# Loading x a second time by columns, and adding each half's projection and depooled sum in turn

## The chip, the cores and the metric

The kernel runs on one core of one Trainium2 chip. The metric is the device time of one execution in microseconds (us). The time of before is the median of three runs. A profile is taken of one more execution, and all rows shown below are from that one.

## The reference

There are 8 sequences of 128 rows, each row 128 wide. A first block adds a projection of the normalized rows and a "depooled" sum over context rows; a second block is a mixture of 8 experts, of which each row takes two. Cut to what matters:

```python
x = x + xattn(layernorm(x), ctx, mask, W_in, b_in, g_res, g_init)
x = x + ffn(layernorm(x), Wr, Wg, Wu, Wd)

def xattn(embeds, patch_embeds, patch_lens, W_in, b_in, g_res, g_init):
    h = rmsnorm(embeds, g_res)
    h = einsum('bld,ed->ble', h, W_in) + b_in      # the projection
    h_patch = rmsnorm(patch_embeds, g_init)
    return depool(h, h_patch, patch_lens)          # decayed sum over h_patch, gathered by row, + h

def ffn(x, Wr, Wg, Wu, Wd):
    scores = softmax(x @ Wr.T)                     # 8 experts, the 2 best are kept
    ...                                            # relu(x Wg) * (x Wu), times Wd, weighted and added
```

## The kernel before

Rows of x stand on the 128 partitions, one sequence beside the other in `x_sb` (128 x 8 x 128). All work up to the router is done in two halves of four sequences, `h` = 0 and 1. Each engine has its own list of instructions, written out by hand and run in that order; semaphores join the lists. There is no planner.

The first block goes so. The layernorm and the rmsnorm are folded: the weights are centred and scaled once (`w_in_c`), so that the raw x is projected and the result is scaled by one number a row, `rstd`, afterwards. VectorE (DVE) takes the row statistics of `x_sb` (L610), and GpSimd (POOL) makes `rstd` of them, one instruction a half (L392). TensorE (PE) must have x with the features on the partitions. So it turns the four tiles of a half (`turn_x`, L875) into PSUM (`ps_x`), ScalarE (ACT) copies them to `x_t` (`copy_xt`, L460), and `project` (L886) multiplies them with `w_in_c` into `ps_g`. A float32 product of 128 x 128 is two matmul instructions in the trace, so that a half's projection is 8 of them, called passes here, and a turn is one.

Beside this runs the depooling. PE multiplies decays with a choice matrix (`mix_decays`, L879, four matmuls of 512 columns), ACT scales the result into `mix` (`scale_mix`, L470), and PE multiplies `mix` with the scaled context rows `patch` into `ps_x` (L913, again 8 passes a half; its semaphore is `depool_ps`).

DVE puts it together: `add_projection` (L612) makes `x_h` = `ps_g` x `rstd` + `x_sb` in four instructions a half and waits for `rstd_ready` and `proj_ps`; `add_depooled` (L622) makes `x1` = `x_h` + `ps_x` in one instruction a half, waits for `depool_ps` and for its own `x_h`, and then has DVE wait until `x1` is written. Before, the order on DVE is

```python
add_projection(0)
add_projection(1)
add_depooled(0)
add_depooled(1)
```

and the statistics of all of `x1` follow (L634 to L637). PE turns `x1` and multiplies it with the router's weights (L923 to L931), DVE picks two experts a row (from L647), and from there PE goes through 23 tiles of 128 rows, each with the weights of one expert. `keep_clock` (L917) are matmuls whose result nobody reads.

The queue of SyncE (SP) loads, in this order: the mask, the context in two halves, x in two halves, small constants, the bias; then it waits for `pick_ready` and loads the expert weights.

Of the kernel before, what the change touches and what calls it, by code (L numbers as in the profile page):

```python
# [7 lines left out]
ACT = mybir.ActivationFunctionType  # L8
# [10 lines left out]
D = 128  # L19
# [5 lines left out]
HALVES = 2  # L25
HB = B // HALVES
HT = HB * S
T = B * S
# [21 lines left out]
C_DESC, C_STEP, C_TILE, C_COL, C_CODE, C_BASE, C_SKIP, C_ROW, C_ALL = 0, 8, 15, 38, 166, 182, 190, 198, 199  # L50


def build(nc, x_rows, ctx_rows, mask_t, params, decays, consts, bias, w_gate_up, w_down, out):
    with ExitStack() as stack:
        def sb(name, shape, dt=F32):
            return stack.enter_context(nc.sbuf_tensor(name, shape, dt))

        def psum(name):
            return stack.enter_context(nc.psum_tensor(name, [P, 512], F32))

        def sem(name):
            return stack.enter_context(nc.semaphore(name))
# [6 lines left out]
        ps_x = [psum(f"ps_x{i}") for i in range(2)]  # L69
        ps_out = [psum(f"ps_out{i}") for i in range(2)]  # L70

        x_sb = sb("x_sb", [P, B, D])
        x_t = sb("x_t", [P, B * S])
# [113 lines left out]
        x_in = [sem(f"x_in{i}") for i in range(2)]  # L187
# [39 lines left out]
        mix_ready = sem("mix_ready")  # L227
        var_ready = sem("var_ready")
        rstd_ready = sem("rstd_ready")
        xt_ps = sem("xt_ps")  # L230
        xt_ready = sem("xt_ready")
        proj_ps = sem("proj_ps")
        xh_ready = sem("xh_ready")
        depool_ps = sem("depool_ps")
# [47 lines left out]
        def cols(h):  # L282
            return slice(h * HT, (h + 1) * HT)

        def seqs(h):
            return slice(h * HB, (h + 1) * HB)
# [4 lines left out]
        def _(sp):  # L291
# [2 lines left out]
            sp.dma_start(mask_i[:], mask_t).then_inc(mask_in, 16)  # L294
            for h in range(HALVES):
                sp.dma_start(ctx_sb[:, seqs(h), :], cv[:, seqs(h), :]).then_inc(ctx_half[h], 16)
            for h in range(HALVES):
                sp.dma_start(x_sb[:, seqs(h), :], xv[:, seqs(h), :]).then_inc(x_in[h], 16)
            sp.dma_start(con[:], consts).then_inc(con_in, 16)
# [145 lines left out]
        def _(act):  # L445
# [3 lines left out]
            def squares(h):  # L449

                act.wait_ge(ctx_half[h], 16)
                for b in range(h * HB, (h + 1) * HB):
                    nc.scalar.activation(ctx_sq[0:PL, b * CW:(b + 1) * CW], ctx_sb[0:PL, b, :], ACT.Square, accum_out=ctx_ss[:, b:b + 1]
                                         ).then_inc(ss_ready, 1)
# [2 lines left out]
            nc.scalar.activation(w_in_c[:], ps_out[1][:, 0:D], ACT.Copy).then_inc(winc_ready, 1)  # L457
            act.wait_ge(rtc_ps, 1)
            nc.scalar.activation(w_rt_c[:], ps_out[0][:, 0:E], ACT.Copy).then_inc(rtc_ready, 1)
            def copy_xt(h):  # L460
                act.wait_ge(xt_ps, h + 1)
                nc.scalar.activation(x_t[:, cols(h)], ps_x[h][:], ACT.Copy).then_inc(xt_ready, 1)

            act.wait_ge(decay_in, 16)
            nc.scalar.activation(decay_hi[:], decay[0:PL, 0:PL], ACT.Copy).then_inc(decay_ready, 1)
            squares(0)
            squares(1)
            copy_xt(0)

            def scale_mix(h):  # L470

# [6 lines left out]
                last.then_inc(mix_ready, 1)  # L478

            scale_mix(0)  # L480
            copy_xt(1)
            scale_mix(1)
            for h in range(HALVES):
                act.wait_ge(x1t_ps, h + 1)
# [65 lines left out]
        def _(dve):  # L550
# [61 lines left out]
            def add_projection(h):  # L612

                dve.wait_ge(rstd_ready, h + 1)
                dve.wait_ge(proj_ps, h + 1)
                for j in range(HB):
                    b = h * HB + j
                    last = nc.vector.scalar_tensor_tensor(x_h[:, b, :], ps_g[h][:, j * D:(j + 1) * D],  # L618
                                                          rstd[:, 0, b:b + 1], x_sb[:, b, :], ALU.mult, ALU.add)
                last.then_inc(xh_ready, 1)  # L620

            def add_depooled(h):  # L622
                dve.wait_ge(depool_ps, h + 1)
                dve.wait_ge(xh_ready, h + 1)
                nc.vector.tensor_tensor(x1[:, seqs(h), :], x_h[:, seqs(h), :],
                                        ps_x[h][:].rearrange("p (b d) -> p b d", b=HB), ALU.add
                                        ).then_inc(x1_ready, 1)
                dve.wait_ge(x1_ready, h + 1)

            add_projection(0)  # L630
            add_projection(1)
            add_depooled(0)
            add_depooled(1)
            at0 = row_stats(x1, 1, 0)  # L634
            at1 = row_stats(x1, 1, 1)
            moments(1, 0, at0)
# [217 lines left out]
        def _(pe):  # L854
            def transpose_half(src, dst, h, done):
                for j in range(HB):
                    last = nc.tensor.transpose(dst[:, j * S:(j + 1) * S], src[:, h * HB + j, :], ident[:])
                last.then_inc(done, 1)
# [13 lines left out]
                                        start=(b == 0), stop=(b == B - 1))  # L872
            last.then_inc(count_ready, 1)

            def turn_x(h):  # L875
                pe.wait_ge(x_in[h], 16)
                transpose_half(x_sb, ps_x[h], h, xt_ps)

            def mix_decays(h):  # L879
                pe.wait_ge(decay_ready, 2)  # L880
                pe.wait_ge(pick_ready, h + 1)
# [2 lines left out]
                                 ).then_inc(mix_ps, 1)  # L884

            def project(h):  # L886
                pe.wait_ge(xt_ready, h + 1)
                for j in range(HB):
                    b = h * HB + j
                    last = nc.tensor.matmul(ps_g[h][:, j * D:(j + 1) * D], x_t[:, b * S:(b + 1) * S], w_in_c[:],  # L890
                                            start=True, stop=True)
                last.then_inc(proj_ps, 1)
# [4 lines left out]
            for h in range(HALVES):  # L897
# [1 line left out]
                    last = nc.tensor.matmul(ps_out[h][0:PL, j * S:(j + 1) * S], seq_rows[:, h * HB + j, :], plug_b[:],  # L899
                                            start=True, stop=True)  # L900
                last.then_inc(plug_bc, 1)
            turn_x(0)
            mix_decays(0)
            mix_decays(1)
            turn_x(1)
            project(0)
            project(1)
            pe.wait_ge(bias_in, 16)
            for h in range(HALVES):
# [218 lines left out]
```

## Time and profile before

| what | value |
|---|---|
| median of 3 runs | 108.83 us (108.09 to 109.18) |
| the profiled execution | 108.37 us |
| its span, first to last instruction | 106.6 us |
| mean granted clock of PE over the span | 0.965 |
| busy share of the span: PE, DVE, ACT, POOL | 88%, 54%, 39%, 56% |

The profiled execution's own time is 1.77 us more than its span, and 0.46 us under the median. PE's share is a mean over two unlike stretches: up to about 29 us, where the engines hand work to each other, and from there to 96 us, where PE goes from one expert tile to the next.

### The profile page before, as it was taken

Reading aid. Unit: us, or ns where it says so; the run is one execution under the profiler, and the core shown is the slowest. Engines: PE = TensorE matmul, PEld = TensorE weight load, DVE = VectorE, ACT = ScalarE, POOL = GpSimd, SP = SyncE. Lnnn points to the kernel's source line nnn. Section 1 sums busy time; section 2 is a strip of 40 time slices with the busy share of each in tenths; the row PEclk is TensorE's granted clock in tenths of the full one; section 3 lists DMA queues with packets and bytes.
Section 4 is the critical chain, followed back from the end, with each engine's and each line's share of the span. In section 5 each row is a group of like instructions: output and inputs, shape, how many; then the busy total and the mean of one; then the engine's idle time right before and its main releaser. Section 6 shows DMA issues by size and latency. Waiting matters only on the chain.

```text
span 106.6 us, 2536 instructions
## 1 busy us (share of the span) xinstructions
PE 94.3 (88%) x842; PEld 89.0 (83%) x842; DVE 57.8 (54%) x180; ACT 42.0 (39%) x122; POOL 60.2 (56%) x75
## 2 busy tenths in 40 slices
PE   0448999989899879999999999999999999999750
PEld 0428897847799769999999999999999999999650
DVE  5677859979795213377733455532222222344891
ACT  3168642249974204332213332233333333343820
POOL 7647940184060777777777777777777333321510
PEclk9999999855899999999999999999999999999998
DMA  2891999913505354899998779987777761009105
GB/s 66 246 359 36 289 424 393 426 51 106 118 2 195 69 208 114 212 317 389 269 324 332 214 152 207 370 264 241 233 222 228 220 218 43 22 22 349 45 0 197
DMA packets 7941, 21.84 MB, mean 205 GB/s; under 512 B 1542, under 2 KB 2442, under 8 KB 7801
## 3 DMA queue, kind: packets, MB, share of 16 engines
q1 hardware_dynamic: 6009, 18.72, 50.7%
q0 software_dynamic: 1344, 2.50, 10.9%
q10 hardware_dynamic: 576, 0.46, 1.4%
q8 instruction: 7, 0.11, 0.4%
q14 instruction: 5, 0.04, 0.2%
HBM read 18.53 MB, written 3.41 MB: 206 GB/s over the span
## 4 chain that ended last, share of the span: by engine, by line
PE 60%; DMA 14%; DVE 9%; POOL 5%; ACT 4%; issue 4%; DVEq 0%; ACTq 0%; POOLq 0%
PE ps_g L993 17%; PE ps_u L1002 17%; PE ps_out L1018 15%; DMA decay<-decays 5%; PE ps_x L976 4%; DMA y_back<-y_d 3%; DMA tok<-tok_d,get_at 3%; PE ps_u L920 3%; PE ps_out L980 2%; DMA y_d<-y_sb,put_at 2%; ACT xr L534 2%; POOL ctx_rms L384 2%; POOL rstd L392 2%; DVE x_h L618 2%; DVE stats L563 2%
## 5 line engine op out<-in xcount | busy, mean ns | idle before, releaser
L425 POOL DMA_INDIRECT y_d<-y_sb,put_at x20 | 20.1, 1004 | 11.9 <-ACT y_sb L520 7.3
L418 POOL DMA_INDIRECT tok<-tok_d,get_at x21 | 21.2, 1008 | 9.4 <-issue 5.8
L993 PE MATMUL ps_g<-tok_t,w_ring 128*128 128x128 f32 x184 | 24.6, 276 | 0.8 <-DVE tok_t L669 0.8
L1018 PE MATMUL ps_out<-wd_all,hid_t 128*128 (+1 forms) x184 | 24.4, 276 | 0.5 <-ACT y_sb L520 0.5
L669 DVE COPY tok_t<-ps_out 128x128 f32<-128x128 f32 x21 | 6.1, 292 | 33.7 <-PE ps_out L980 33.7
L1002 PE MATMUL ps_u<-tok_t,w_ring 128*128 128x128 f32 x184 | 24.3, 275 | 0.0
L993 PEld LDWEIGHTS ps_g<-tok_t,w_ring 128*128 128x128 f32 x184 | 22.4, 192 | 1.3 <-DVE tok_t L669 1.1
L1018 PEld LDWEIGHTS ps_out<-wd_all,hid_t 128*128 128x128 f32 x184 | 22.4, 192 | 0.6 <-DVE hid_t L746 0.6
L1002 PEld LDWEIGHTS ps_u<-tok_t,w_ring 128*128 128x128 f32 x184 | 22.4, 192 | 0.0
L499 ACT ACTIVATE relu_g<-ps_g 128x512 f32<-128x512 f32 x23 | 13.7, 596 | 17.8 <-PE ps_g L993 17.8
L746 DVE TENSOR_TENSOR hid_t<-relu_g,ps_u 128x512 f32<-128x512 f32 x23 | 15.6, 679 | 2.9 <-PE ps_u L1002 2.9
L520 ACT ACTIVATE y_sb<-ps_out 128x128 f32<-128x128 f32 x20 | 5.5, 277 | 25.0 <-PE ps_out L1018 25.0
L980 PE MATMUL ps_out<-ident,tok 128*128 128x128 f32 x21 | 5.8, 276 | 0.3 <-DMA tok<-tok_d,get_at 0.3
L1042 PE MATMUL ps_x<-y_part,slot_token 128*128 128x128 bf16 x72 | 4.5, 219 | 1.1 <-POOL y_part L433 1.1
L1042 PEld LDWEIGHTS ps_x<-y_part,slot_token 128*128 128x128 bf16 x72 | 4.2, 98 | 1.3 <-issue 1.3
L395 POOL TENSOR_TENSOR rstd<-var_e,half_neg 128x8 f32<-128x8 f32 x1 | 1.6, 1636 | 6.4 <-DVE var_e L576 6.4
L976 PEld LDWEIGHTS ps_x<-pick_slot,xr 128*128 128x128 f32 x32 | 4.8, 231 | 0.3 <-issue 0.2
L920 PE MATMUL ps_u<-hit 120*120 120x512 bf16 x11 | 4.9, 574 | 0.0
L976 PE MATMUL ps_x<-pick_slot,xr 128*128 128x128 f32 x32 | 4.7, 311 | 0.0
L491 ACT ACTIVATE xr<-x,shift,rstd 128x128 f32<-128x128 f32 x8 | 3.2, 482 | 3.5 <-POOL shift L397 3.5
L862 PE MATMUL ps_u<-mask_f,tri 120*120 120x8 f32 x2 | 0.5, 342 | 4.1 <-DVE mask_f L587 4.1
L409 POOL TENSOR_TENSOR code_tile<-in_tile,con 128x368 f16<-128x368 bf16 x1 | 1.7, 1701 | 4.2 <-DMA tok_d<-xr 4.2
(153 smaller groups left out, 119.1 us busy)
## 6 DMA issues: line engine op xcount, KB each, us to landing
w_ring<-w_gate_up SPq DMA_DIRECT2D x23, 512.0 KB, 4.8
wd_all<-w_down SPq DMA_DIRECT2D x1, 2048.0 KB, 7.8
ctx_sb<-ctx_rows SPq DMA_DIRECT2D x2, 512.0 KB, 5.7
y_d<-zeros SPq DMA_DIRECT2D x4, 256.0 KB, 5.6
y_back<-y_d SPq DMA_DIRECT2D x2, 512.0 KB, 4.0
x_sb<-x_rows SPq DMA_DIRECT2D x2, 256.0 KB, 6.7
tok_d<-xr SPq DMA_DIRECT2D x2, 256.0 KB, 3.2
tok<-tok_d,get_at POOLq DMA_INDIRECT x21, 5.4
```

Source lines behind the costliest of these rows:

```text
L418: nc.gpsimd.indirect_dma_start(out=tok[:, j, :], out_offset=None, in_=tok_d, in_offset=bass.IndirectOffsetOnAxis(ap=get_at[:, j:j + 1], ax ...
L425: nc.gpsimd.indirect_dma_start(out=y_d, out_offset=bass.IndirectOffsetOnAxis(ap=put_at[:, j:j + 1], axis=0), in_=y_sb[:, j, :], in_offset= ...
L499: nc.scalar.activation(relu_g[:, j % 2, :], ps_g[j % 2][:], ACT.Relu).then_inc(relu_done, 1)
L669: nc.vector.tensor_copy(tok_t[:, j % 3, :], src).then_inc(tokt_ready, 1)
L746: nc.vector.tensor_tensor(hid_t[:, j % 2, :], relu_g[:, j % 2, :], ps_u[j % 2][:], ALU.mult).then_inc(hid_done, 1)
L920: nc.tensor.matmul(ps_u[1][0:PL, :], hit[:, 0, 0:PL], hit[:, 0:HB, :], start=True, stop=True)
L976: last = nc.tensor.matmul(ps_x[1][:, j * P:(j + 1) * P], xr[:, b, :], pick_slot[:, j, b, :], start=(b == 0), stop=(b == B - 1))
L980: last = nc.tensor.transpose(ps_out[0][:, 0:P], tok[:, j, :], ident[:])
L993: last = nc.tensor.matmul(ps_g[j % 2][:, c * P:(c + 1) * P], w_ring[:, j % RING, c * P:(c + 1) * P], tok_t[:, j % 3, :], start=True, stop= ...
L1002: last = nc.tensor.matmul(ps_u[j % 2][:, c * P:(c + 1) * P], w_ring[:, j % RING, F + c * P:F + (c + 1) * P], tok_t[:, j % 3, :], start=Tru ...
L1018: last = nc.tensor.matmul(ps_out[1][:, 0:D], hid_t[:, j % 2, c * P:(c + 1) * P], wd[:, c * D:(c + 1) * D], start=(c == 0), stop=(c == FC - 1))
L1042: last = nc.tensor.matmul(ps_x[b // HB][:, (b % HB) * D:(b % HB + 1) * D], slot_token[:, at, b * S:(b + 1) * S], y_part[:, at, c, :], star ...
```

## The change

x is laid out a second time in HBM, by columns (`x_cols`, 128 x 1024, a row for each feature), and SP loads it in two halves straight into `x_t`, ahead of the two halves of `x_sb`. The turns on PE and the copies on ACT go. PE projects half 0 ahead of the matmuls on decays, and half 1 behind them. DVE adds projection and depooled sum of half 0, and then those of half 1.

```diff
             for h in range(HALVES):
                 sp.dma_start(ctx_sb[:, seqs(h), :], cv[:, seqs(h), :]).then_inc(ctx_half[h], 16)
             for h in range(HALVES):
+                sp.dma_start(x_t[:, cols(h)], x_cols[:, cols(h)]).then_inc(xt_in[h], 16)
+            for h in range(HALVES):
                 sp.dma_start(x_sb[:, seqs(h), :], xv[:, seqs(h), :]).then_inc(x_in[h], 16)
...
-            def copy_xt(h):
-                act.wait_ge(xt_ps, h + 1)
-                nc.scalar.activation(x_t[:, cols(h)], ps_x[h][:], ACT.Copy).then_inc(xt_ready, 1)
-
...
-            copy_xt(0)
...
             scale_mix(0)
-            copy_xt(1)
             scale_mix(1)
...
-            add_projection(0)
-            add_projection(1)
-            add_depooled(0)
-            add_depooled(1)
+            for h in range(HALVES):
+                add_projection(h)
+                add_depooled(h)
...
-            def turn_x(h):
-                pe.wait_ge(x_in[h], 16)
-                transpose_half(x_sb, ps_x[h], h, xt_ps)
-
...
             def project(h):
-                pe.wait_ge(xt_ready, h + 1)
+                pe.wait_ge(xt_in[h], 16)
...
-            turn_x(0)
+            project(0)
             mix_decays(0)
             mix_decays(1)
-            turn_x(1)
-            project(0)
             project(1)
...
+        "x_cols": xs.transpose(2, 0, 1).reshape(D, T),
```

On PE, from the last work ahead of the turns to the depooling, the instructions of before stand so (L857 is a turn, L882 and L883 are the decays, L890 is the projection, L913 the depooling; square brackets hold the semaphores waited for):

```order
L857 MATMUL ps_x<-ident,x_sb 128x128 [waits x_in0]
L857 MATMUL ps_x<-ident,x_sb 128x128 x3
L882 MATMUL ps_u<-pick,decay_hi 120x512 [waits pick_ready,decay_ready]
L883 MATMUL ps_u<-pick,decay_lo 120x512
L882 MATMUL ps_u<-pick,decay_hi 120x512 [waits pick_ready,decay_ready]
L883 MATMUL ps_u<-pick,decay_lo 120x512
L857 MATMUL ps_x<-ident,x_sb 128x128 [waits x_in1]
L857 MATMUL ps_x<-ident,x_sb 128x128 x3
L890 MATMUL ps_g<-w_in_c,x_t 128x128 [waits xt_ready]
L890 MATMUL ps_g<-w_in_c,x_t 128x128 x3
...
L913 MATMUL ps_x<-patch,mix 128x128 [waits patch_ready,mix_ready,bias_in]
```

And so with the change (L880 is the projection, L872 and L873 the decays, L901 the depooling):

```order
L880 MATMUL ps_g<-w_in_c,x_t 128x128 [waits xt_in0]
L880 MATMUL ps_g<-w_in_c,x_t 128x128 x3
L872 MATMUL ps_u<-pick,decay_hi 120x512 [waits pick_ready,decay_ready]
L873 MATMUL ps_u<-pick,decay_lo 120x512
L872 MATMUL ps_u<-pick,decay_hi 120x512 [waits pick_ready,decay_ready]
L873 MATMUL ps_u<-pick,decay_lo 120x512
L880 MATMUL ps_g<-w_in_c,x_t 128x128 [waits xt_in1]
L880 MATMUL ps_g<-w_in_c,x_t 128x128 x3
L901 MATMUL ps_x<-patch,mix 128x128 [waits patch_ready,mix_ready,bias_in]
```

The first half's projection stands where the first four turns stood, the second half's behind the decays, and the depooling follows it at once.

On DVE the adding up to the statistics of `x1` stands so before (L618 is `add_projection`, L625 `add_depooled`; `x` is `x1`):

```order
L618 SCALAR_TENSOR_TENSOR x_h<-ps_g,rstd,x_sb 128x128 [waits proj_ps,rstd_ready]
L618 SCALAR_TENSOR_TENSOR x_h<-ps_g,rstd,x_sb 128x128 x3
L618 SCALAR_TENSOR_TENSOR x_h<-ps_g,rstd,x_sb 128x128 [waits proj_ps,rstd_ready]
L618 SCALAR_TENSOR_TENSOR x_h<-ps_g,rstd,x_sb 128x128 x3
L625 TENSOR_TENSOR x<-x_h,ps_x 128x512 [waits xh_ready,depool_ps]
L625 TENSOR_TENSOR x<-x_h,ps_x 128x512 [waits xh_ready,depool_ps,x1_ready]
L563 BN_STATS stats<-x 128x6 [waits x1_ready]
```

And so with the change (L613 and L620 are the two):

```order
L613 SCALAR_TENSOR_TENSOR x_h<-ps_g,rstd,x_sb 128x128 [waits proj_ps,rstd_ready]
L613 SCALAR_TENSOR_TENSOR x_h<-ps_g,rstd,x_sb 128x128 x3
L620 TENSOR_TENSOR x<-x_h,ps_x 128x512 [waits xh_ready,depool_ps]
L613 SCALAR_TENSOR_TENSOR x_h<-ps_g,rstd,x_sb 128x128 [waits proj_ps,rstd_ready,x1_ready]
L613 SCALAR_TENSOR_TENSOR x_h<-ps_g,rstd,x_sb 128x128 x3
L620 TENSOR_TENSOR x<-x_h,ps_x 128x512 [waits xh_ready,depool_ps]
L558 BN_STATS stats<-x 128x6 [waits x1_ready]
```

The first `x1` moved ahead of the second half's `x_h`, which now waits for it (`x1_ready`).

## Rows read from the trace of the kernel before

**Rows 1.** The chain of waits, 12 to 21 us: start us, us, what.

```profile
12.47 1.96 POOL rstd L392 x2
...
14.46 0.84 DVE x_h L618 x3
...
16.62 0.60 DVE x L625
...
17.25 0.70 DVE x L625
...
17.97 1.65 DVE stats L563 x8
...
20.73 0.19 DVE top L647
```

**Rows 2.** Waits by who waited for whom, 12 to 18 us: total, times, longest.

```profile
DVE x_h L618 <- POOL rstd L392: 1.3, 1, 1.3
```

**Rows 3.** POOL in order of time: to 13.4 us, and to 14.44 us.

```profile
12.44 1.01 POOL L392 TENSOR_TENSOR rstd<-var_e,half_neg 128x4 f32<-128x4 f32 x1
...
12.44 1.98 POOL L392 TENSOR_TENSOR rstd<-var_e,half_neg 128x4 f32<-128x4 f32 x2
```

**Rows 4.** PE in order of time, passes of L890 begun before 14.1 us.

```profile
12.78 1.56 PE L890 MATMUL ps_g<-w_in_c,x_t 128*128 128x128 f32 x8
```

**Rows 5.** DVE in order of time, 14.3 to 18 us.

```profile
14.46 1.13 DVE L618 SCALAR_TENSOR_TENSOR x_h<-ps_g,rstd,x_sb 128x128 f32<-128x128 f32 x4 [1.26 <-POOL rstd L392]
...
16.54 1.40 DVE L625 TENSOR_TENSOR x<-x_h,ps_x 128x512 f32<-128x512 f32 x2
```

**Rows 6.** PE in order of time, 9 to 17 us.

```profile
9.31 1.11 PE L857 MATMUL ps_x<-ident,x_sb 128*128 128x128 f32 x4
10.08 0.78 PE L882 MATMUL ps_u<-pick,decay_hi 120*120 120x512 f32 x1
...
11.94 1.05 PE L857 MATMUL ps_x<-ident,x_sb 128*128 128x128 f32 x4
12.78 2.46 PE L890 MATMUL ps_g<-w_in_c,x_t 128*128 128x128 f32 x16
15.08 1.95 PE L913 MATMUL ps_x<-patch,mix 121*128 121x128 f32 x16
```

**Rows 7.** Turns on PE: ns of one, min/median/max, first and last start us.

```profile
L857 PE MATMUL ps_x<-ident,x_sb x8: 415/421/474, 9.3 to 12.6; 128*128 128x128 f32 x8
...
L857 PE MATMUL ps_g<-ident,x x8: 272/273/328, 17.3 to 18.4; 128*128 128x128 f32 x8
```

**Rows 8.** Stretches: us, length, PE, PEld, DVE, ACT, POOL busy, clock, DMA, GB/s.

```profile
9.30:11.00 1.70, 1.70 (x7) 1.55 (x7) 1.70 (x6) 1.25 (x5) 1.70 (x2) 1.00 0.49 88
...
20.67:24.00 3.33, 2.97 (x36) 1.46 (x35) 2.66 (x14) 1.20 (x4) 2.92 (x4) 0.50 0.33 127
24.00:27.50 3.50, 3.50 (x21) 2.80 (x18) 3.21 (x14) 3.50 (x12) 1.19 (x1) 0.50 0.50 118
```

**Rows 9.** ACT in order of time, 10 to 15 us.

```profile
11.38 1.14 ACT L476 ACTIVATE mix<-ps_u,ctx_rms 120x128 f32<-120x128 f32 x4 [0.32 <-PE ps_u L883]
...
13.52 1.14 ACT L476 ACTIVATE mix<-ps_u,ctx_rms 120x128 f32<-120x128 f32 x4
```

**Rows 10.** The loads of `x_sb`: issue ns, first and last issue us; us to landing.

```profile
L298 SPq DMA_DIRECT2D x_sb<-x_rows x2: 432/497/562, 2.2 to 2.7; - x2
...
DMA to landing us min/median/max: 6.6/6.7/6.7
```

**Rows 11.** DVE in order of time, the statistics of `x_sb`.

```profile
10.32 0.86 DVE L563 BATCH_NORM_STATS2 stats<-x_sb 128x6 f32<-128x128 f32 x4
...
13.03 0.17 DVE L576 TENSOR_SCALAR var_e<-mv 128x4 f32<-128x4 f32 x1
```

**Rows 12.** PE in order of time, the router and the first tile's rows.

```profile
18.62 1.95 PE L929 MATMUL ps_x<-w_rt_c,x_t 128*128 128x8 f32 x16
...
25.78 2.77 PE L976 MATMUL ps_x<-pick_slot,xr 128*128 128x128 f32 x16
```

More of the change, by code:

```diff
@@ L50, with build @@
 C_DESC, C_STEP, C_TILE, C_COL, C_CODE, C_BASE, C_SKIP, C_ROW, C_ALL = 0, 8, 15, 38, 166, 182, 190, 198, 199
-def build(nc, x_rows, ctx_rows, mask_t, params, decays, consts, bias, w_gate_up, w_down, out):
+def build(nc, x_rows, x_cols, ctx_rows, mask_t, params, decays, consts, bias, w_gate_up, w_down, out):
     with ExitStack() as stack:
@@ L229, in build @@
         rstd_ready = sem("rstd_ready")
-        xt_ps = sem("xt_ps")
-        xt_ready = sem("xt_ready")
+        xt_in = [sem(f"xt_in{h}") for h in range(HALVES)]
         proj_ps = sem("proj_ps")
```

## The prediction

> **What bounds the kernel now.** I read the chain of waits first. Between 12 and 21 us it runs through POOL's `rstd`, then through DVE without a break: eight `x_h`, two `x1`, the statistics, the choice of experts [rows 1]. Whatever makes DVE end the second `x1` earlier than 17.94 us moves the rest of the kernel, and nothing else in this stretch does; the expert tiles from 29 us on are PE's and the change doesn't touch them.
>
> Who starts that run on DVE? The table of waits says POOL's `rstd`, 1.3 us [rows 2]. That must be checked against the code, since the first `x_h` waits for two semaphores, and only for the first half of each. In order of time POOL's first `rstd` ended at 12.44 + 1.01 = 13.45 us, and it is the second that ended at 14.42 [rows 3]. PE's first eight passes of the projection, which are half 0, ended at 12.78 + 1.56 = 14.34 [rows 4]. The first `x_h` started at 14.46 [rows 5]. So I read the wait as one for the projection of half 0, and the name of POOL as a coincidence: its second `rstd` happened to end just then. Between 13.45 and 14.46 lies 1.01 us that an earlier projection could free. That is the most the change can give on this path.
>
> PE in that stretch has no gap: four turns from 9.31, the decays from 10.08, four turns from 11.94, sixteen passes of projection from 12.78, sixteen of depooling from 15.08 [rows 6]. It is slow in the first part: the same turn takes 421 ns there and 273 ns at 17.3 us [rows 7]. The granted clock is given as 1.00 for 9.3 to 11 us too [rows 8], but durations that differ by so much on the same instruction say that PE worked at the lower level (1.2 GHz) then; I go by the durations.
>
> **The change part by part.** *PE.* Removed: eight turns. The second four stood from 11.94 to 12.78, 0.84 us or 0.21 us a pass [rows 6]. Moved: half 0's projection, eight passes, takes the place of the first four turns. At 0.21 us a pass it needs 1.68 us there, 0.84 more than the turns did, so the decays come 0.84 later; the second four turns are gone behind them, which gives the 0.84 back. Half 1's projection thus begins at 12.78, where half 0's began before, and ends at 14.34. Half 0's depooling follows in the place of half 1's projection, whose sixteen passes ended at 12.78 + 2.46 = 15.24 [rows 6]. Before, it began only at 15.08. So the depooling ends about 0.9 us earlier than before, at 15.24 for half 0; the projection of half 0 is there by about 11.2.
>
> *ACT.* Removed: two copies of about 0.6 us beside idle time; worth nothing by themselves, as nobody but the projection waited for them. The scaling into `mix` started at 11.38 and takes 1.14 us a half [rows 9]. It waits for the decays, so the first moves to 11.38 + 0.84 = 12.22 and ends at 13.36, the second ends at 14.50, against 14.66 before. Depooling wants them at 14.34 and 15.24: covered, with 1.0 and 0.7 us to spare.
>
> *DVE.* The first `x_h` now waits for `rstd` alone and starts at about 13.48. Four take 1.13 us [rows 5]: 14.61. Next in DVE's list stands the first `x1`, which waits for half 0's depooling: 15.24. This is the new wait, 0.63 us, and behind it is queued half 1's `x_h`, whose `rstd` (14.42) and projection (14.34) are both there. Nothing on DVE can pass it. From 15.24 on: `x1` 0.70, four `x_h` 1.13, `x1` 0.70, and three handovers, since each of these steps now waits for the one before it, or for PE. A handover is bounded by two rows: 0.03 us where DVE went on to the second `x1` (16.62 + 0.60 to 17.25, [rows 1]), 0.12 us from the projection's end to the first `x_h` (14.34 to 14.46). The sum is 15.24 + 2.53 = 17.77, plus 0.09 to 0.36: 17.86 to 18.13. Before, the second `x1` ended at 17.94 [rows 5]. The change on the path is -0.08 to +0.19 us; I take about 0.09 a handover, between the two, and get 18.04 - 17.94, rounded to **+0.1 us**. The early start of a microsecond is eaten by the wait for the depooling (0.63 us) and by the fact that before the two halves of `x_h` ran without a pause ahead of an `x1` that found everything ready.
>
> *What is late next.* The router's product ended at 18.62 + 1.95 = 20.57 and DVE's next step began just after that [rows 1, 12]. With half 0's `x1` earlier, half 0's turn moves ahead, but the second half's stays where it is, and the router's products stand behind both on PE; they can only end slightly earlier. DVE's statistics still follow both halves. No gain there.
>
> *The loads.* SP issues two more loads of 256 KB ahead of `x_sb`. The columns take the places of the old ones, whose landings were 2.2 + 6.6 = 8.8 and 2.7 + 6.7 = 9.4 [rows 10]; PE wants half 0 at 9.31, so it has 0.5 us to spare. The loads of `x_sb` follow at the same pace of 0.6 us each, at 10.0 and 10.6. DVE reaches its statistics at 10.32 [rows 11], so this is hidden, narrowly for half 0. If the cover is gone and they land later by up to 0.3 us, DVE still ends its statistics (13.2, [rows 11]) before `rstd` frees `x_h`; up to another 0.63 falls into the new wait. Beyond that each microsecond costs one. The DMA engines have room for it: their share from 9.3 to 11 us is 0.49 [rows 8]. The constants, the bias and the expert weights come about 1.2 us later at most; the first of them is wanted at 14.34 (bias, queued right behind `x_sb`, so at about 11), the weights at 29. Nothing.
>
> Against the profiled execution's 108.37 the sum is 108.47; the median of the runs is 0.46 above that execution, so I forecast **108.9 us**, a measurement of no change. About 1% (1.1 us) is what this kernel's runs can tell from none: the three of before are that far apart.
>
> **The rivals.** *Faster, the depooling is there in time.* If PE reached its upper level by about 12.3 us, half 0's depooling would end by 14.6 and the wait would be nil: 13.48 + 1.13 + 0.70 + 1.13 + 0.70 = 17.14, plus 0.09 to 0.36, which is 0.4 to 0.7 us before 17.94: 108.1 to 108.4. For it: PE's load before 13.8 us is made of other instructions now. Against: it is as continuous as it was, pass for pass.
>
> *The table of waits is right after all*, and the first `x_h` waits for something that ends at 14.42. Then the projection gains nothing and the serial order costs: 14.46 + 3.66 + 0.09 to 0.36 = 18.21 to 18.48, 0.3 to 0.5 us more than before: 109.1 to 109.4. The code speaks against it, since the first half's count is enough.
>
> *Slower, the clock falls early.* The granted clock is 0.50 from 20.67 to about 27.5 [rows 8], after a stretch in which PE was busy by its rows but mostly with router products of eight columns [rows 12]. With the change PE stands still from about 16.9, when it has turned half 0 of `x1`, to about 18, when half 1 comes. If the clock falls to the lower level there, ahead of the router, its sixteen passes at 0.21 instead of 0.11 us take 1.6 us more and the logits come about 1.5 us after DVE wants them. It decides from the point at which the fall comes before 18.6. Part comes back, as the low stretch then ends earlier: the sixteen passes of 25.78 to 28.55 [rows 12] would take about 0.8 less, against the 1.95 of sixteen at the upper level [rows 6]. I price it at +0.2 to +1.5, middle +0.9: 109.8. The Trainium skill, in "TensorE: Matmul & The Clock Gate", section "What's actually happening", says that the default state is throttled and that activity releases the throttle. By that sentence less work on PE is no pure gain, which speaks against this change; the trace agrees so far as that the clock of the early stretch is the low one by its durations (421 against 273 ns, [rows 7]), and that it falls behind the router's products. No row shows a fall as early as 17 us, so the chance stays small.
>
> *Slower, the columns come late.* If they land where I put `x_sb` (10.0), PE's whole list stands still behind the first projection, the decays too, and depooling ends 0.7 us later: 109.6. It decides from 9.31 on. Against it: same size, same runs, same place in the queue as the loads that landed at 8.8.
>
> **How the numbers follow.** Forecast 0.70 (its own range 108.5 to 109.3), faster by the clock 0.11, the table of waits 0.07, the clock's early fall 0.07, late columns 0.05. The range 108.0 to 109.8 takes in the first three and the lower part of the last two. Faster by over 1% (under 107.7) would need the fast rival and a low draw: 0.08. Slower by over 1% (over 109.9) is the upper half of these and a high draw: 0.10. Within 1%: 0.82.
>
> **What would show it.** In the changed kernel's profile: the first `x_h` at about 13.5; then idle time on DVE of about 0.6 us ended by PE's depooling; two blocks of projection with the decays between them; the second `x1` ending within 0.2 us of 17.94; PE idle at about 17 us; `x_sb` landing after 10 us with DVE's statistics hardly later. I am wrong if the depooling ends before 14.6, if DVE waits for `x_sb`, or if the granted clock falls before 18.6.

## The result and the profile after

The changed kernel took 108.81 us (median of 20 runs, 107.69 to 110.59), the kernel before 109.09 us in the same comparison (20 runs, 107.54 to 111.98). A ratio, here and below, compares only the runs of each kernel that lie within 1.5% of its fastest, the rest counting as disturbed. It is 1.0065, 95% interval 1.0035 to 1.0095. In a second comparison (e10) it was 109.06 (6 runs) against 108.35 (29 runs), ratio 1.0124 (1.0047 to 1.0201). So the time lies beside the forecast of 108.9 us, and the medians differ by -0.3 and by +0.7 us. Both ratios, though, have intervals above 1: they say 0.65 and 1.2% slower, the second of them more than the 1% within which the forecast put the change with a chance of 0.82. The sign is looked into at the end of the next section.

Two executions of the changed kernel were profiled. The one of the first comparison has something of its own in its first 9 us (last section), so the stage is read from the second one (e10), and from the first where it says so. DVE in order of time, changed kernel, second profile (start us, us, what; in brackets the idle time before it and who ended it):

```profile
7.50 0.21 DVE L595 TENSOR_SCALAR plug_b<-plug 8x128 bf16<-8x128 f32 x1
...
9.87 0.86 DVE L558 BATCH_NORM_STATS2 stats<-x_sb 128x6 f32<-128x128 f32 x4
...
13.00 1.13 DVE L613 SCALAR_TENSOR_TENSOR x_h<-ps_g,rstd,x_sb 128x128 f32<-128x128 f32 x4 [0.26 <-POOL rstd L393]
15.29 0.69 DVE L620 TENSOR_TENSOR x<-x_h,ps_x 128x512 f32<-128x512 f32 x1 [1.17 <-PE ps_x L901]
16.02 1.13 DVE L613 SCALAR_TENSOR_TENSOR x_h<-ps_g,rstd,x_sb 128x128 f32<-128x128 f32 x4
17.25 0.69 DVE L620 TENSOR_TENSOR x<-x_h,ps_x 128x512 f32<-128x512 f32 x1
```

Against [rows 5]: the first `x_h` starts at 13.00 instead of 14.46, and the second `x1` ends at 17.94, the very time of before. What lies between is the idle 1.17 us ahead of the first `x1`. That the two times are the same to the digit is chance, as the table below shows: this execution came to the stage 0.45 us earlier and took 0.45 us longer over it. PE of the same execution, in order of time:

```profile
8.86 2.07 PE L880 MATMUL ps_g<-w_in_c,x_t 128*128 128x128 f32 x8
10.59 0.77 PE L872 MATMUL ps_u<-pick,decay_hi 120*120 120x512 f32 x1
...
12.44 1.91 PE L880 MATMUL ps_g<-w_in_c,x_t 128*128 128x128 f32 x8
14.14 2.01 PE L901 MATMUL ps_x<-patch,mix 121*128 121x128 f32 x16
...
16.42 0.60 PE L851 MATMUL ps_g<-ident,x 128*128 128x128 f32 x4
17.99 0.66 PE L851 MATMUL ps_g<-ident,x 128*128 128x128 f32 x4 [0.97 <-DVE x L620]
18.48 1.91 PE L917 MATMUL ps_x<-w_rt_c,x_t 128*128 128x8 f32 x16
```

The order of work is the one worked out: projection of half 0, decays, projection of half 1 at 12.44 (before, half 0's stood there, at 12.78 [rows 4]), depooling from 14.14 instead of 15.08 [rows 6], and about a microsecond without work between the two halves' turns of `x1`. The table of waits, 12 to 18 us, now names the wait that was forecast, where before it named POOL [rows 2]:

```profile
DVE x L620 <- PE ps_x L901: 1.2, 1, 1.2
```

Executions begin this stage at different times, so I measure it from the start of `plug_b`, which releases PE's chain, to the end of the second `x1`. The four parts of the span (us):

| profile | `plug_b` starts | to the end of the second `x1` | to the first expert product | to the end | span |
|---|---|---|---|---|---|
| before | 7.95 | 9.99 | 10.99 | 77.67 | 106.6 |
| changed, first profile | 8.86 | 10.47 | 11.19 | 78.08 | 108.6 |
| changed, second profile (e10) | 7.50 | 10.44 | 11.18 | 77.88 | 107.0 |
| changed, additions in the old order (e1) | 8.68 | 9.02 | 10.91 | 77.59 | 106.2 |
| the same with `patch` late (e11) | 7.72 | 8.81 | 11.39 | 77.98 | 105.9 |
| the same kernel as e11, another execution (e7) | 7.72 | 9.56 | 10.36 | 77.46 | 105.1 |
| before with the new loads only (e3) | 7.79 | 9.82 | 10.80 | 77.49 | 105.9 |
| changed with `patch` late (e4) | 8.00 | 9.83 | 10.85 | 77.62 | 106.3 |

### The profile page after: what moved, and what is told of

It is laid out like the page before. It is cut to its first block, busy times and chain, and to the rows that moved or that the text cites. A ratio compares the mean times of both kernels' runs of the same rounds, so it can differ in the third digit from the quotient of the medians.

```text
span 108.6 us, 2520 instructions
## 1 busy us (share of the span) xinstructions
PE 93.5 (86%) x834; PEld 89.0 (82%) x834; DVE 58.7 (54%) x180; ACT 40.8 (38%) x120; POOL 60.3 (56%) x75
## 4 chain that ended last, share of the span: by engine, by line
PE 67%; DVE 14%; DMA 9%; issue 4%; ACT 3%; DVEq 1%; POOLq 0%; ACTq 0%
PE ps_g L981 17%; PE ps_u L990 16%; PE ps_out L1006 15%; PE ps_x L964 4%; DMA y_back<-y_d 4%; PE ps_g L880 3%; DMA tok<-tok_d,get_at 3%; PE ps_u L908 3%; PE ps_out L968 2%; DVE hit L588 2%; DMA y_d<-y_sb,put_at 2%; ACT xr L529 2%; DVE stats L558 2%; DVE x L620 1%; DVE x_h L613 1%
```

## The experiments

Theory: the loads by columns and PE's new order let the projection and the depooling be ready a microsecond earlier, and the new order of DVE's additions (projection and depooled sum of half 0, then of half 1) takes that microsecond back, because `x_h` of half 1 stands ready behind an `x1` that still waits. Main rivals: the projection was never what DVE waited for; the extra loads cost; PE's clock sets the stage.

**e1 and e11: the changed kernel with DVE's old order** (both `x_h`, then both `x1`). e1 has this edit alone. e11 holds POOL's `patch` back besides, by the line shown under e4 and e12.

```diff
-            for h in range(HALVES):
-                add_projection(h)
-                add_depooled(h)
+            add_projection(0)
+            add_projection(1)
+            add_depooled(0)
+            add_depooled(1)
```

> The changed kernel with one part undone: DVE adds in the old order (both projections, then both depooled sums); the loads by columns and PE's new order stay. Theory (the new order on DVE makes it wait for half 0's depooling and gives back what the early projection won): x_h starts near 13.5 us, all eight run without a pause to about 15.6, both x1 find their depooling ready and end near 17.0, 0.9 to 1.0 us ahead of before's 17.94; time 0.7 to 1.0 us under before (ratio 0.991 to 0.994). Rival, the loads cost (x_sb late, or a busier memory in the first 11 us): DVE's statistics of x_sb start late and the time is before's or above, ratio 0.998 to 1.006. Rival, the order on DVE is indifferent: the ratio is the changed kernel's, about 1.00 to 1.01.

Measured: e1 107.8 us (12 runs) against 108.41 of before (18 runs), ratio 1.0032 (0.9976 to 1.0087). The expected 0.991 to 0.994 did not come. The stage took 9.02 us. The old order was then run, with `patch` late, beside the unaltered changed kernel, e10:

> The changed kernel as it is, beside the others on one chip. Theory: within 0.5% of before, and 0.7 to 1.0 us above the kernel with the old order of adding (e11); a wait of 0.6 us or more on DVE ahead of the first x1. Rival (the order is indifferent): within 0.3 us of e11.

> Loads by columns, PE's new order, the old order of adding, and patch behind hit, a second time, beside the changed kernel on one chip. Theory: 0.5 to 1.0 us under before, ratio 0.990 to 0.996; the second x1 ends 9.0 to 9.6 us after plug_b. Rival: the first measurement of it was a good draw, ratio 0.998 to 1.003.

e10 109.06 us (6 runs), e11 107.95 (12 runs), before 108.35. e11 is about a microsecond under e10, as expected. Against before neither expectation held: e10's ratio is 1.0124, and e11's is 1.0021 (0.9975 to 1.0067), inside the range of its rival. DVE in e11, in order of time:

```profile
7.72 0.21 DVE L596 TENSOR_SCALAR plug_b<-plug 8x128 bf16<-8x128 f32 x1
...
12.98 2.24 DVE L614 SCALAR_TENSOR_TENSOR x_h<-ps_g,rstd,x_sb 128x128 f32<-128x128 f32 x8
15.13 1.40 DVE L621 TENSOR_TENSOR x<-x_h,ps_x 128x512 f32<-128x512 f32 x2
```

and PE's projection of half 1 and depooling in e11:

```profile
12.66 1.29 PE L882 MATMUL ps_g<-w_in_c,x_t 128*128 128x128 f32 x8
13.79 1.95 PE L903 MATMUL ps_x<-patch,mix 121*128 121x128 f32 x16
```

No bracket is left: DVE goes from the first `x_h` to the second `x1` without an idle stretch, and the depooling is done when it gets there. The stage is 8.81 us against 10.44. Part of that 1.6 us is PE's, whose eight passes took 1.29 us here and 1.91 in e10; e4, below, gives the comparison at the same 1.29 and with `patch` late in both. Of the 1.18 us that e11's stage is shorter than before's, 0.40 comes back in the next part of the table and 0.31 behind it: its sixteen passes for the first tile's rows, from 24.47 us on, took 3.06 us against 2.77 [rows 12].

**e2: before with the new order of additions alone** (e1's diff the other way round, on the kernel before).

> The kernel before with one part alone: DVE adds half 0's projection and depooled sum, then half 1's; x is turned on PE as before. Theory: half 0's depooling ends near 16.1 us, so that the first x1 waits for it some 0.5 us, then x1 0.70, four x_h 1.13 and x1 0.70 follow with three handovers: the second x1 ends near 18.8, 0.8 us later than before; ratio 1.006 to 1.009. Rival, the order is indifferent: ratio 0.998 to 1.002. Rival, the order helps since half 0 of x1 is turned earlier: under 0.998.

Measured: 109.25 us against 108.41 (ratio 1.0172, 1.0101 to 1.0243), stage 11.61. DVE in order of time:

```profile
14.98 1.12 DVE L618 SCALAR_TENSOR_TENSOR x_h<-ps_g,rstd,x_sb 128x128 f32<-128x128 f32 x4 [1.62 <-PE ps_g L889]
17.10 0.69 DVE L625 TENSOR_TENSOR x<-x_h,ps_x 128x512 f32<-128x512 f32 x1 [0.99 <-PE ps_x L912]
17.82 1.13 DVE L618 SCALAR_TENSOR_TENSOR x_h<-ps_g,rstd,x_sb 128x128 f32<-128x128 f32 x4
19.05 0.69 DVE L625 TENSOR_TENSOR x<-x_h,ps_x 128x512 f32<-128x512 f32 x1
```

Two things follow. Without the rest of the change, too, DVE waits in front of the first `x1`, for 0.99 us in this execution; the stage is 1.62 us longer than before's, where 0.8 was expected, but PE was slower as well, and one profile does not part the two. And the wait of the first `x_h` is named here as one for PE's projection, with the same code that [rows 2] put down to POOL: PE was slower in this execution (sixteen passes 3.21 us, 2.46 before), so POOL's second `rstd` no longer happened to end last. The reading of that row as a coincidence holds.

**e3: before with the loads by columns into a tile that nobody reads**, ahead of the loads of `x_sb`.

```diff
+            for h in range(HALVES):
+                sp.dma_start(x_c[:, cols(h)], x_cols[:, cols(h)]).then_inc(xt_in[h], 16)
             for h in range(HALVES):
                 sp.dma_start(x_sb[:, seqs(h), :], xv[:, seqs(h), :]).then_inc(x_in[h], 16)
```

> The kernel before with the two loads by columns added ahead of x_sb, into a tile that nobody reads; x is still turned on PE, so that x_sb's landing now holds up the turns. Theory: x_sb lands 1.2 us later, near 10.0 and 10.6, the turns wait for it from 9.31, so PE comes 0.7 us later and the time rises by 0.5 to 0.8 us (ratio 1.004 to 1.008): a cost that the changed kernel doesn't have, since its PE reads the columns. Its profile tells how late x_sb, the constants and the bias land, which is what the changed kernel pays. Rival, the loads disturb the context's landing or the engines: the context lands over 0.5 us later than in before, or instructions of DVE and ACT that don't read x become longer; ratio over 1.010.

Measured: 109.27 us (6 runs, 107.67 to 111.76) against 108.41, ratio 1.0191 (1.012 to 1.0263) from three runs, which is the side of the rival. Its profile shows no place for such a cost. PE's turns began at 9.28, against 9.31 in [rows 6], and the halves of `x_sb` had landed at 9.2 and 9.9. From the products ahead to the turns it was 1.13 us instead of 1.00, so the first turn waited for `x_sb` by about 0.13 us, not by 0.7. The stage took 9.82 us, no longer than before, though with a PE that was a little faster (the first eight passes of the projection 1.27 us, before 1.56 [rows 4]).

**e4 and e12: `patch` held back.** POOL's first `patch` sometimes ran into DVE's `hit` (last section). The same line was added to the changed kernel (e4) and to the one before (e12):

```diff
+            pool.wait_ge(hit_ready, HALVES)
             for h in range(HALVES):
                 scale_patches(h)
```

> The changed kernel with one wait added: POOL starts to scale the context (patch) only when DVE has written both halves of hit. In the profile of the changed kernel the context landed 0.8 us earlier than in that of before, POOL's first patch ran from 5.60 beside DVE's second hit, and that hit took 1759 ns instead of 692, which put all that follows on DVE and PE 0.9 us later. Theory: this is a matter of when the context lands in an execution and not of the change; with the wait the second hit takes about 0.69 us in every execution, DVE waits 0.6 to 1.5 us for half 0's depooling as without it, and the time is the changed kernel's or up to 0.5 us less (ratio to before 0.997 to 1.004). Rival, the collision is what the changed kernel loses (its loads let the context land earlier each time): ratio 0.990 to 0.995.

> The kernel before with patch behind hit alone, to tell what of the gain of e11 is this wait's. Theory: the wait only cuts off the executions in which the context lands before 5.7 us and hit takes over a microsecond; the time is before's or up to 0.3 us less, ratio 0.997 to 1.001. Rival: the wait is most of the gain, ratio 0.990 to 0.996.

Measured: e4 108.81 us against 108.41 (ratio 1.0151, 1.0071 to 1.0232), e12 109.29 against 108.35 (1.0085, 1.0036 to 1.0134). Both ratios lie above what was expected; the line gains nothing by itself. But e4 and e11 differ in the order of additions alone, and in their profiles PE works alike, 1.29 us for the eight passes. DVE in e4, in order of time:

```profile
8.00 0.23 DVE L596 TENSOR_SCALAR plug_b<-plug 8x128 bf16<-8x128 f32 x1
...
13.18 1.13 DVE L614 SCALAR_TENSOR_TENSOR x_h<-ps_g,rstd,x_sb 128x128 f32<-128x128 f32 x4
15.19 0.69 DVE L621 TENSOR_TENSOR x<-x_h,ps_x 128x512 f32<-128x512 f32 x1 [0.88 <-PE ps_x L902]
15.91 1.12 DVE L614 SCALAR_TENSOR_TENSOR x_h<-ps_g,rstd,x_sb 128x128 f32<-128x128 f32 x4
17.14 0.69 DVE L621 TENSOR_TENSOR x<-x_h,ps_x 128x512 f32<-128x512 f32 x1
```

9.83 us in e4, 8.81 in e11: the order of additions costs 1.02 us in the changed kernel. Against the order of work before the whole change is a tie, 9.83 in e4 and 9.82 in e3, whose first eight passes took 1.27 us. So at this pace of PE the loads and PE's new order give a microsecond (9.82 to 8.81), and the new order on DVE takes it back.

**e7: the changed kernel with both edits**, e1's and e4's: the same kernel as e11, measured on another chip.

> Loads by columns and PE's new order, the old order of adding on DVE, and POOL's patch behind hit. Theory: measured from the end of plug_b, which starts PE's chain, the second x1 ends about 9.0 us later, against 10.0 in the profile of before and 9.8 to 10.5 with the new order; no hit over 0.75 us; time 0.5 to 1.0 us under before, ratio 0.990 to 0.996. Rival, the gain of the old order with loads by columns was one of chance in one profile: 9.6 to 10.0 us from plug_b, and ratio 0.998 to 1.004.

Measured: 107.3 us (6 runs) against 107.95 (11 runs), ratio 0.9948 (0.9891 to 1.0005), the lowest of all; e11 repeats it with 1.0021, so the gain against before was not reproduced. PE's eight passes took 1.91 us in its profile, as in e10, so these two are the second like pair (apart from `patch`): 9.56 against 10.44, 0.88 us. DVE in order of time:

```profile
14.68 1.13 DVE L614 SCALAR_TENSOR_TENSOR x_h<-ps_g,rstd,x_sb 128x128 f32<-128x128 f32 x4 [0.59 <-PE ps_g L882]
...
16.59 0.69 DVE L621 TENSOR_TENSOR x<-x_h,ps_x 128x512 f32<-128x512 f32 x1 [0.19 <-PE ps_x L903]
```

With PE this slow two small waits remain, 0.59 and 0.19 us, in place of one of 1.17. The same kernel had none in e11: the pace of PE in an execution moves the stage by 0.75 us. Sorted by that pace (half 1's eight passes of projection, in all kernels with the loads and PE's new order), the stages are:

| half 1's passes, us | DVE half by half | both `x_h` first |
|---|---|---|
| 1.06 | none | 9.02 (e1), 8.72 (e6, below) |
| 1.29 | 9.83 (e4) | 8.81 (e11) |
| 1.91 | 10.47 (first profile), 10.44 (e10), 10.54 (e5, below) | 9.56 (e7) |

**e9: the waits on PE's side.** In the changed kernel the depooling of half 0 is put ahead of the projection of half 1, and the decays of half 0 ahead of everything.

```diff
-            project(0)
             mix_decays(0)
+            project(0)
             mix_decays(1)
-            project(1)
...
             for h in range(HALVES):
+                if h == 1:
+                    project(1)
```

> The changed kernel with PE's list put otherwise: decays of half 0, projection of half 0, decays of half 1, depooling of half 0, projection of half 1, depooling of half 1. DVE keeps the new order. Theory (DVE's first x1 waits for what stands ahead of half 0's depooling in PE's list): the depooling comes eight passes earlier, the wait on DVE falls from 0.9 to 1.5 us to under 0.2, and the second x1 ends about 9.4 us after plug_b if the clock rises 5.5 to 6 us after it, 9.9 if 7 us after it (9.8 and 10.5 in the changed kernel): 0.5 us less; ratio to before 0.992 to 1.000. Rival, the wait is for mix or the context: it stays, and the second x1 ends 9.8 to 10.5 us after plug_b.

Measured: 109.48 us (12 runs) against 108.35, ratio 1.009 (1.0029 to 1.0151); stage 9.99. DVE and then PE, in order of time:

```profile
15.05 0.69 DVE L620 TENSOR_TENSOR x<-x_h,ps_x 128x512 f32<-128x512 f32 x1 [0.43 <-PE ps_x L902]
16.05 1.13 DVE L613 SCALAR_TENSOR_TENSOR x_h<-ps_g,rstd,x_sb 128x128 f32<-128x128 f32 x4 [0.30 <-PE ps_g L880]
```

```profile
9.92 0.75 PE L872 MATMUL ps_u<-pick,decay_hi 120*120 120x512 f32 x1 [0.51 <-DVE pick L601]
```

The wait ahead of the first `x1` fell from 1.17 to 0.43 us, the way the theory says but not under 0.2, and `x_h` of half 1 now waits 0.30 us for its projection, while PE stands 0.51 us ahead of the decays, which before had the projection to cover DVE's `pick`. The stage is 0.45 us shorter than in e10; the times can't tell such a gain (medians 109.48 and 109.06, ratios 1.009 and 1.0124).

**e5, e6, e8: early products on PE**, to raise its clock before the stage: five products of `ident` with itself at the start, two of `hit` behind the counts, in tiles that nobody has written yet. e5 is the changed kernel with them, e6 has e1's order besides, e8 is the kernel before with them.

```diff
+            pe.wait_ge(ident_ready, 1)
+            for _ in range(5):
+                nc.tensor.matmul(ps_g[0][:, 0:P], ident[:], ident[:], start=True, stop=True)
...
             last.then_inc(count_ready, 1)
+            for _ in range(2):
+                nc.tensor.matmul(ps_g[1][0:PL, :], hit[:, 0, 0:PL], hit[:, 0:HB, :], start=True, stop=True)
```

> The changed kernel with matmuls that nobody reads in PE's early idle time: five of ident with itself from 1.7 us, two of 512 columns behind the counts at 7 us, into ps_g, so that PE is at work from 1.7 us on. Theory: the wait of the new order on DVE is one for PE at its lower level; if the matmuls raise the clock before 9 us, a turn-sized pass takes 0.11 us instead of 0.21, half 0's depooling ends ahead of 14 us, the first x1 follows its x_h without a wait, and the second x1 ends near 17.3 us (0.65 us ahead of 17.94). What the time does besides hangs on when the clock then falls: ratio 0.985 to 1.005. Rival, the wait is for something else than PE's passes (mix, the context): the wait on DVE stays over 0.5 us although the clock is up.

> The same early matmuls with the old order of adding on DVE. Theory: x_h waits for rstd alone and the second x1 ends near 17.0, about 0.3 us ahead of the same kernel with the new order, since each handover between dependent steps costs about 0.09 us; ratio 0.982 to 1.000. Rival, the new order is the better one as soon as depooling is in time: the second x1 ends later here than there.

> The kernel before with the early matmuls alone; x is turned on PE. Theory: with PE at its upper level the turns cost half, the projection of half 0 is there before rstd, x_h starts near 13.5 us as in the changed kernel, and the second x1 ends near 17.0: the loads by columns then buy nothing, and the time is within 0.3 us of the kernel with both the loads and the old order; ratio 0.985 to 1.000. Rival, the turns and ACT's copies hold x_h up also at the upper level: the second x1 ends 0.5 us or more later than with the loads.

Measured against 107.95 of before: e5 108.86 (ratio 1.0058, 0.9993 to 1.0123), e6 107.98 (0.9981, 0.9914 to 1.0047), e8 109.44 (1.0087, 0.9998 to 1.0176). Two stretches of e5 (from:to us, length, busy time of PE, PEld, DVE, ACT, POOL, granted clock, DMA share, GB/s):

```profile
5.50:8.70 3.20, 1.34 (x10) 0.61 (x10) 2.65 (x5) 1.63 (x10) 1.26 (x1) 1.00 1.01 352
9.00:15.50 6.50, 6.47 (x29) 5.95 (x30) 5.26 (x25) 3.93 (x18) 5.67 (x7) 0.50 0.73 248
```

In e5 the two products on `hit` took 0.64 us at 6.7 us and ran at the upper level (2.4 GHz); in e8 the same two took 1.11 us, so there the clock had not risen (it is given as 1.00 for that time, as in [rows 8]; I go by the durations again). PE then stood idle for 1.67 us in e5, and from 9.0 to 15.5 us, right where the stage lies, its granted clock is 0.50 (1.2 GHz). So the early products did not bring the upper level into e5's stage, and its wait ahead of the first `x1` was 1.22 us. e8's stage took 9.98 us, before's 9.99, and its second `x1` ended at 17.77, not near 17.0.

e6 is the exception. Two of its stretches:

```profile
9.00:12.00 3.00, 3.00 (x12) 2.67 (x12) 2.93 (x15) 0.80 (x5) 2.83 (x5) 0.50 0.77 178
12.20:15.50 3.30, 3.30 (x27) 2.82 (x25) 3.02 (x14) 1.66 (x7) 1.77 (x2) 1.00 1.00 427
```

The upper level was there from 12.2 us on, half 1's passes took 1.06 us, and the stage 8.72, the shortest of all. Half 0's depooling was done at about 14.17 us there (eight passes from 13.11 on, 1.06 us), when the first four `x_h` were (13.03 + 1.13 = 14.16). By these two times the new order on DVE would have had next to no wait with such a PE; but e6 adds in the old order, and no profile shows the new order with a PE this fast. What the upper level would do to the wait thus stays untested. The microsecond that the order costs is shown for the two slower paces only.

**What the times say of the order.** Each chip had a kernel with either order, and in the runs that enter the ratios the old order is ahead each time: e11 107.89 against e10 108.85, e1 107.66 against e4 108.75, e6 107.84 against e5 108.75 (medians; the means differ by 0.94, 0.78 and 0.84 us, with 95% intervals of 0.6, 0.8 and 0.9 to either side, the last of which reaches zero). e5 and e6 differ in the order alone, the other two pairs in the wait of `patch` as well, which gains nothing by itself.

**Why the ratios lie above 1.** The profiles account for 0 to 0.4 us (10.44 against 9.99, where PE was slower too, 9.83 against 9.82, and 0.2 each in the two parts behind). The rest shows in the mean granted clock that each timed run lists. Of the 58 runs of before that list it (those of the first comparison don't), 22 have 0.978 to 0.984, and they are 1.1 to 1.9 us shorter in the median than those of about 0.966 in the same comparison; of the changed kernel's 26 runs none has it, 24 of them lie at 0.962 to 0.968. Of before's 15 runs that enter the ratio of the second comparison 12 are of the shorter kind, and none of the changed kernel's. Among the runs at 0.962 to 0.969 the medians are:

| compared together | us (runs) |
|---|---|
| e9 to e12 | before 109.19 (17), changed (e10) 108.85 (5), e11 107.90 (9), e9 109.44 (8), e12 109.29 (8) |
| e1 to e4 | before 108.81 (12), e1 107.87 (8), e2 109.25 (4), e4 108.81 (6) |
| e5 to e8 | before 108.62 (6), e7 107.50 (3), e5 108.75 (5) |

There the changed kernel is level with before (-0.3; e4 0.0), and with the old order of additions it is 0.9 to 1.3 us ahead of both, about the microsecond of the stage; counted from the runs that enter the ratios alone, 0.4 to 0.8 us ahead of before. In the runs at 0.978 and above e7 is 0.7 us below before (3 runs), but e1 and e11 are 0.5 to 0.6 above it (3 and 2 runs); and no ratio of the old order with the loads has an interval below 1; so a gain of it on before is possible, not shown. Nor does the table clear the change: if the change itself keeps the short kind of execution away, the 0.65 and 1.2% are its price.

Two profiles show what the higher mean is: in e3 (0.981) and e7 (0.984) the low stretch behind the router is short. Two stretches of e10, then of e7:

```profile
21.10:24.00 2.90, 1.96 (x34) 1.28 (x35) 2.22 (x11) 1.24 (x4) 2.63 (x4) 0.50 0.08 28
24.00:27.50 3.50, 3.50 (x19) 2.80 (x17) 3.24 (x14) 3.50 (x12) 1.16 (x1) 0.50 0.48 119
```

```profile
21.75:24.50 2.75, 2.75 (x36) 1.61 (x33) 2.20 (x10) 2.40 (x7) 2.47 (x4) 0.50 0.04 15
24.50:27.50 3.00, 2.56 (x19) 2.13 (x17) 2.76 (x15) 3.00 (x11) 0.00 (x0) 0.92 0.65 167
```

and the sixteen passes that fetch the first tile's rows, in e10 and in e7:

```profile
25.75 2.99 PE L964 MATMUL ps_x<-pick_slot,xr 128*128 128x128 f32 x16
```

```profile
25.11 1.95 PE L966 MATMUL ps_x<-pick_slot,xr 128*128 128x128 f32 x16
```

At the lower level for most of their time they take 2.99 us (2.77 in [rows 12]), at the upper 1.95; the first expert product stands behind them. Why the low stretch is short in some executions, and why the changed kernel had none of these, no run settles. Over all kernels it was 3 of 56 runs where DVE adds half by half, 38 of 120 where both `x_h` come first: counts that point to DVE's order, and with it to PE's idle microsecond ahead of the second half's turns, which is missing with the old order. No run shows how that would act on the clock four microseconds later, so it stays open.

## Why the prediction was right, and where it was off

The forecast is a time on the clock of one execution. So that executions can be compared, its times are taken here from the start of `plug_b` too (7.95 us in the profile of before).

- **The first `x_h` waits for the projection of half 0, not for `rstd`** (forecast 13.48, or 5.53 us after `plug_b`): 5.50, 5.18 and 5.51 us after it in e10, e4 and e9, where before had 6.51, and e2 names PE. Right; the rival that trusted the table of waits falls. In e4 it followed the statistics without a gap.
- **Depooling of half 0 at 15.24**, 7.29 us after `plug_b`: done at 15.27 in e10 and 15.16 in e4. By the stage's own clock that is 7.77 and 7.16 us. So the agreement of e10 with 15.24 is luck: the stage began 0.45 us earlier and PE was 0.48 us later in it. This is the term that was mis-sized. The sum took half 1's eight passes from one execution (1.56 us), and they took 1.06 to 1.91.
- **The new wait of 0.63 us**: 1.17 in e10, where the depooling was 0.48 us late, and 0.88 in e4, where `x_h` was 0.35 us early. An early `x_h` only lengthens the wait; a late depooling lengthens the stage.
- **Three handovers of 0.03 to 0.12 us**: in e10 0.04 (15.98 to 16.02), 0.10 (17.15 to 17.25) and, on the first, 0.02. Right, in the lower half of the bounds.
- **Second `x1` at 17.86 to 18.13**, 9.91 to 10.18 us after `plug_b`: 17.94 (e10) and 17.83 (e4), but 10.44 and 9.83 us after `plug_b`, and 10.47 in the first profile, where it ended at 19.33. None lies inside: the pace of PE moves it by more than the range allowed. That the change makes no difference at one pace of PE is right (9.83 in e4, 9.82 in e3).
- **No gain behind `x1`**: the router's products ended at 20.39, before at 20.57, the stretch to the first expert product was 11.18 against 10.99. Right.
- **`x_sb` lands later and is hidden**: issued from 3.3 us on and 6.3 us on the way, so about 9.6 and 10.3; the statistics began at 9.87 right behind `pick`. Right. The rows of e10's two loads:

```profile
L299 SPq DMA_DIRECT2D x_sb<-x_rows x2: 502/572/643, 3.3 to 4.0; - x2
...
DMA to landing us min/median/max: 6.3/6.3/6.3
```

- **The clock's early fall**: did not come. It fell at about 21.1 us in e10, 20.67 before [rows 8], in spite of PE's idle 0.97 us at 17 us, which was there as forecast. But the prediction looked for a cost of the clock ahead of the router only. The counts of short low stretches (none of 26 runs of the changed kernel, 22 of 58 of before) hint at one behind it, of 1.1 to 1.9 us in the executions concerned; that stays open. **Late columns**: did not come; PE's first projection followed its predecessor without a gap (it began at 8.86, behind products that began at 7.86 and took 1.07).
- **Depooling in time by the clock**: in e6 the clock rose by about 12.2 us and the depooling was done at 14.17, both as this rival wanted, but DVE added in the old order there; with the new order it was not tested.
- What the prediction did not price: that the tie is made of a gain and a loss of a microsecond each, which can be had apart. It took the change as one piece, though its own working had both terms (1.01 us freed on the first `x_h`, a wait behind it on an engine that works in order).

## What to carry to other kernels

Work made ready earlier is worth only what the next step in an in-order engine's list can use: price the wait that follows at once, and put a piece that is ready (here 1.13 us of `x_h`) ahead of the piece that must wait, not behind it. Where an instruction waits for several semaphores, look in order of time which of its producers ended last for the count it needs, since the name in a table of waits can be that of another half that ended by chance just then. Compare profiles from an event that starts the stage, and like with like in the clock that the engine had, before a difference of a microsecond is put down to an edit: one and the same kernel (e7 and e11) had stages of 9.56 and 8.81 us, and times of 0.5% under before and 0.2% over it.

## What the runs showed of the hardware

In three profiles shown here DVE and POOL held each other up where both read two tiles of SBUF, and the one that began first ran through. In the first profile of the changed kernel POOL's `patch` began at 5.60 us:

```profile
5.60 1.27 POOL L375 TENSOR_TENSOR patch<-ctx_sb,par 120x512 f32<-120x512 f32 x1 [1.17 <-DMA ctx_sb<-ctx_rows]
```

and DVE's second `hit` at 5.66. Its durations there (ns, min/median/max, first and last start us):

```profile
L588 DVE TENSOR_TENSOR hit<-t,bpos x2: 691/1225/1759, 5.0 to 5.7; 120x512 bf16<-120x512 f32 x2
```

The second took 1759 ns instead of 691, 1.07 us more, and `plug_b`, with PE's whole chain, started at 8.86 instead of 7.50. That is 1.36 of the 1.6 us by which this profile's span is longer than e10's (108.6 and 107.0). In e1 it met the scan behind `hit`, which takes 0.41 us alone (e10, 7.05):

```profile
7.34 1.30 DVE L594 TENSOR_TENSOR_SCAN plug<-ones,bound 8x128 f32<-8x128 f32 x1
```

beside a `patch` from 7.11 to 8.37. In e3 DVE was first, and POOL paid, 1.65 us instead of 1.27:

```profile
5.83 1.65 POOL L378 TENSOR_TENSOR patch<-ctx_sb,par 120x512 f32<-120x512 f32 x1 [1.39 <-DMA ctx_sb<-ctx_rows]
```

Where `patch` was not held back it waited for the context to land, and it started at 5.60 to 7.11 us in these executions; by what it met, `plug_b` started at 7.50 to 8.86. The Trainium skill, in "GPSIMD Engine Reference", section "Key points", says that GpSimd shares its SBUF interfaces with VectorE and contends with instructions of two SBUF inputs; the trace agrees: in these three cases the later of the two waited out most of what was left of the earlier one. Holding `patch` back (e4, e12) did away with the meeting at `hit` and brought no time; `patch` then met the scan, which took 0.63 us in both instead of 0.41.
